# Gated feed-forward: the last products split between VectorE and GpSimd, and unread TensorE work at the last scale

### What is the reference?

```python
def act_qdq(x):
    scale = jnp.maximum(jnp.max(jnp.abs(x)) / qmax, 1e-12)
    return jnp.clip(jnp.round(x / scale), -qmax - 1.0, qmax) * scale
...
x = act_qdq(x)
up = act_qdq(x @ lpbq_dequant(w_up).T)          # 2048 x 768
gate = act_qdq(x @ lpbq_dequant(w_gate).T)
sig = fixed_qdq_u16(jax.nn.sigmoid(gate))
gate = act_qdq(gate * sig)
o = act_qdq(gate * up)
return o @ lpbq_dequant(w_down).T               # 2048 x 256
...
x = x + jnp.tanh(g_ffn[0]) * _L0_ffn_ref(_layernorm(x, axis=-1), ...)
```

### Which lines change?

Of the six gated products VectorE keeps the tiles 0, 2 and 4. For these ScalarE writes the rounded `up` tile into the two PSUM tensors `sc`, and VectorE multiplies in two halves, with `up` from PSUM and the gate's integers from SBUF. GpSimd makes the tiles 1, 3 and 5: it subtracts the constant from `up`, from two of the gate tiles too (ScalarE does it for the third), and multiplies; VectorE still takes all six maxima. After the last scale VectorE rounds the first half of tile 0 itself, ScalarE rounds tiles 1 to 4, and the second half of tile 0 comes last. TensorE makes four products of 512 columns of `w_dn` after the fifth of the six maxima (counted over all scales, the last but one) and three behind the last scale's products, into a bank that is overwritten later and that nobody reads. The last store but one takes three token tiles, and a fifth store takes the last one.

```diff
@@ -50,7 +50,10 @@
 WEIGHTS_AT = [i for i in range(1, STEPS) if i % TT not in (2, 9)][:2 * W_STEPS]
 TURNED_AT = [36, 37, 38, 39, 48, 49, 50, 51]
 LAYERNORM_AT = [36, 37, 40, 44, 48, 50]
-ACT_ROUNDS = [0, 1, 3, 4]
+ACT_ROUNDS = [1, 2, 3, 4]
+POOL_PRODUCTS = [1, 3, 5]
+DVE_PRODUCTS = [0, 2, 4]
+AWAKE = (4, 3)
 X, GATE, UP, GS, OUT = range(5)
...
@@ -420,10 +426,11 @@
             sp.wait_ge(desk_full, desk_before(PAIRS, "Ob3'") + 1)
             sp.dma_start(wd_nat[:, :, :].rearrange("p (o a) m -> p o (a m)", o=M // P),
                          w_down.rearrange("(o p) m -> p o m", p=P)).then_inc(wf_in[2], 16)
-            for c in range(4):
-                sp.wait_ge(dn_free, 4 * c + 4)
-                sp.dma_start(out_v[:, 4 * c:4 * c + 4, :], xacc[:, 4 * c:4 * c + 4, :]).then_inc(y_out, 16)
-            sp.wait_ge(y_out, 64)
+            stored = [0, 4, 8, 12, 15, TOK]
+            for j0, j1 in zip(stored, stored[1:]):
+                sp.wait_ge(dn_free, j1)
+                sp.dma_start(out_v[:, j0:j1, :], xacc[:, j0:j1, :]).then_inc(y_out, 16)
+            sp.wait_ge(y_out, 80)
         @block.gpsimd
...
@@ -526,6 +533,19 @@
                 pool.wait_ge(sg_ready, it + 1)
                 nc.gpsimd.tensor_scalar(int_s[it % 2], sig[it % 2], SIG, 0.0, ALU.mult, ALU.add).then_inc(s_int, 1)
+            for k, it in enumerate(POOL_PRODUCTS):
+                pool.wait_ge(u_rnd, k + 1)
+                nc.gpsimd.tensor_scalar(up[:, it, :], up[:, it, :], -ROUND, 1.0, ALU.add, ALU.mult).then_inc(u_int, 1)
+            for k, it in enumerate(POOL_PRODUCTS):
+                g = gate[:, it, :]
+                pool.wait_ge(u_int, k + 1)
+                if k < 2:
+                    pool.wait_ge(gs_rnd, k + 1)
+                    nc.gpsimd.tensor_scalar(g, g, -ROUND, 1.0, ALU.add, ALU.mult).then_inc(gs_whole, 1)
+                    pool.wait_ge(gs_whole, k + 1)
+                else:
+                    pool.wait_ge(gs_last, 1)
+                nc.gpsimd.tensor_tensor(g, up[:, it, :], g, ALU.mult).then_inc(o_made_pool, 1)
         @block.scalar
...
@@ -708,15 +728,43 @@
                 nc.scalar.activation(sig[it % 2], int_a[it % 2], ACT.Sigmoid,
                                      scale=scb[:, GATE, 0:1]).then_inc(sg_ready, 1)
             act.wait_ge(gm_ready, 3)
-            for it in range(FT):
+            def round_up_psum(k):
+                it = DVE_PRODUCTS[k]
+                for h in range(2):
+                    if k:
+                        act.wait_ge(o_half, 2 * (k - 1) + h + 1)
+                    nc.scalar.activation(sc[h][:, :], up[:, it, h * 2 * CHUNK:(h + 1) * 2 * CHUNK], ACT.Copy,
+                                         bias=ROUND, scale=scb[:, UP, 1:2]).then_inc(u_psum, 1)
+            def round_gs(k):
+                g = gate[:, POOL_PRODUCTS[k], :]
+                nc.scalar.activation(g, g, ACT.Copy, bias=ROUND, scale=scb[:, GS, 1:2]).then_inc(gs_rnd, 1)
+            def int_gs(k):
+                if k >= 2:
+                    act.wait_ge(o_half, 2 * (k - 1))
+                nc.scalar.activation(int_b[k % 2], gate[:, DVE_PRODUCTS[k], :], ACT.Copy,
+                                     scale=scb[:, GS, 1:2]).then_inc(gs_int, 1)
+            round_up_psum(0)
+            for it in POOL_PRODUCTS:
                 nc.scalar.activation(up[:, it, :], up[:, it, :], ACT.Copy, bias=ROUND,
                                      scale=scb[:, UP, 1:2]).then_inc(u_rnd, 1)
             act.wait_ge(gm_ready, 4)
-            for it in range(1, FT):
-                if it >= 2:
-                    act.wait_ge(o_made, it - 1)
-                nc.scalar.activation(int_b[it % 2], gate[:, it, :], ACT.Copy, scale=scb[:, GS, 1:2])\
-                  .then_inc(gs_int, 1)
+            round_gs(0)
+            int_gs(1)
+            round_up_psum(1)
+            round_gs(1)
+            int_gs(2)
+            round_up_psum(2)
+            round_gs(2)
+            act.wait_ge(gs_rnd, 3)
+            g = gate[:, POOL_PRODUCTS[2], :]
+            nc.scalar.activation(g, g, ACT.Copy, bias=-ROUND).then_inc(gs_last, 1)
             act.wait_ge(gm_ready, 5)
             for it in ACT_ROUNDS:
                 nc.scalar.activation(gate[:, it, :], gate[:, it, :], ACT.Copy, bias=ROUND,
...
@@ -1038,28 +1086,50 @@
             global_scales(3, GS, GS + 1)
             nc.vector.tensor_scalar(int_b[0], gate[:, 0, :], scb[:, GS, 1:2], None, ALU.mult).then_inc(gs0_int, 1)
             dve.wait_ge(gs0_int, 1)
-            for it in range(FT):
-                g = gate[:, it, :]
-                dve.wait_ge(u_rnd, it + 1)
-                if it:
-                    dve.wait_ge(gs_int, it)
-                nc.vector.scalar_tensor_tensor(out=g, in0=up[:, it, :], scalar=ROUND, in1=int_b[it % 2],
-                                               op0=ALU.subtract, op1=ALU.mult).then_inc(o_made, 1)
-                dve.wait_ge(o_made, it + 1)
-                lane_maxima(OUT, it, g)
+            def product_half(k, h):
+                cols = slice(h * 2 * CHUNK, (h + 1) * 2 * CHUNK)
+                dve.wait_ge(u_psum, 2 * k + h + 1)
+                if k:
+                    dve.wait_ge(gs_int, k)
+                nc.vector.scalar_tensor_tensor(out=gate[:, DVE_PRODUCTS[k], cols], in0=sc[h][:, :], scalar=ROUND,
+                                               in1=int_b[k % 2][:, cols], op0=ALU.subtract, op1=ALU.mult)\
+                  .then_inc(o_half, 1)
+            for k in range(3):
+                for h in range(2):
+                    product_half(k, h)
+                dve.wait_ge(o_half, 2 * k + 2)
+                lane_maxima(OUT, DVE_PRODUCTS[k], gate[:, DVE_PRODUCTS[k], :])
+                if k:
+                    dve.wait_ge(o_made_pool, k)
+                    lane_maxima(OUT, POOL_PRODUCTS[k - 1], gate[:, POOL_PRODUCTS[k - 1], :])
+            dve.wait_ge(o_made_pool, 3)
+            lane_maxima(OUT, POOL_PRODUCTS[2], gate[:, POOL_PRODUCTS[2], :])
             largest(OUT, OUT + 1, 4 * FT, FT)
             nc.vector.tensor_tensor(unit[:, OUT:OUT + 1], sc1[:, UP, 0:1], sc1[:, GS, 0:1], ALU.mult)\
               .then_inc(gm_unit, 1)
             global_scales(4, OUT, OUT + 1)
             nc.vector.tensor_scalar(tgs[:, :], tg[:, 1:2], scb[:, OUT, 0:1], None, ALU.mult).then_inc(gm_unit, 1)
-            for it in range(FT):
-                g = gate[:, it, :]
+            def round_here(g, n):
+                nc.vector.tensor_scalar(g, g, scb[:, OUT, 1:2], ROUND, ALU.mult, ALU.add).then_inc(o_rnd2, 1)
+                dve.wait_ge(o_rnd2, n)
+            def quantised(g):
+                nc.vector.tensor_scalar(g, g, ROUND, None, ALU.subtract).then_inc(o_quant, 1)
+            halves = [gate[:, 0, h * 2 * CHUNK:(h + 1) * 2 * CHUNK] for h in range(2)]
+            round_here(halves[0], 1)
+            quantised(halves[0])
+            for it in range(1, FT):
                 if it in ACT_ROUNDS:
                     dve.wait_ge(o_rnd, ACT_ROUNDS.index(it) + 1)
                 else:
-                    nc.vector.tensor_scalar(g, g, scb[:, OUT, 1:2], ROUND, ALU.mult, ALU.add).then_inc(o_rnd2, 1)
-                    dve.wait_ge(o_rnd2, it + 1 - sum(1 for t in ACT_ROUNDS if t < it))
-                nc.vector.tensor_scalar(g, g, ROUND, None, ALU.subtract).then_inc(o_quant, 1)
+                    round_here(gate[:, it, :], 2)
+                quantised(gate[:, it, :])
+            round_here(halves[1], 3)
+            quantised(halves[1])
             dve.wait_ge(gm_unit, 4)
             for j in range(TOK):
                 dve.wait_ge(dn_full, j + 1)
...
@@ -1349,11 +1419,19 @@
                     find_scales(1, GATE, GATE + 1)
             find_scales(2, UP, UP + 1)
             find_scales(3, GS, GS + 1)
+            def stay_awake(count):
+                for _ in range(count):
+                    mm(ob[:, :], w_dn[:, 0, 0:P], w_dn[:, 0:2, :].rearrange("p a m -> p (a m)"))
+            pe.wait_ge(fg_free, 8 * FT)
+            pe.wait_ge(wd_free, N_DN)
+            pe.wait_ge(lane_max, 4 * FT - 1)
+            stay_awake(AWAKE[0])
             find_scales(4, OUT, OUT + 1)
-
-            pe.wait_ge(fg_free, 8 * FT)
+            stay_awake(AWAKE[1])
             pe.wait_ge(gm_ready, 5)
-            pe.wait_ge(wd_free, N_DN)
             def down(j, it):
                 last = mm(result(j), gate[:, it, j * P:(j + 1) * P], w_dn[:, it, :], it == 0, it == FT - 1)
...
@@ -1365,6 +1443,7 @@
                 pe.wait_ge(o_quant, it + 1)
                 for j in range(TOK // 2):
                     down(j, it)
+            pe.wait_ge(o_quant, FT + 1)
             for j in range(TOK // 2, TOK):
                 pe.wait_ge(dn_free, j - TOK // 2 + 1)
                 for it in range(FT):
```

(5 more changed lines are left out.)

### What did one profiled run look like?

One profiled execution on the slowest core, in us unless ns is written; L12 is line 12 of the kernel. 1 busy time (PEld: TensorE's weight loads), 2 busy tenths in 40 slices (PEclk: granted clock), 3 DMA queues, 4 the chain that ended last, 5 costly groups with the idle time before them and its releaser, 6 DMA issues.

```text
span 1413.8 us, 20450 instructions
## 1 busy us (share of the span) xinstructions
PE 1282.3 (91%) x7154; PEld 707.6 (50%) x7154; DVE 954.8 (68%) x1256; ACT 605.3 (43%) x740; POOL 972.6 (69%) x448
## 2 busy tenths in 40 slices
PE   5899999999999899999999999999998788699138
PEld 3555545554555455545554555555554334377137
DVE  5666667666766576667766667666766885668972
ACT  3344444444444344444444344444443334248730
POOL 6677787778777788788778777887787787302100
PEclk8899999999999999999999999999999999799669
DMA  4000000000000000000000000000001000000001
GB/s 121 8 5 1 1 12 5 1 1 13 5 1 1 4 16 1 1 1 16 1 1 2 17 1 1 1 16 1 1 1 46 5 1 1 23 0 0 0 0 60
DMA packets 24447, 13.99 MB, mean 10 GB/s; under 512 B 13962, under 2 KB 24076, under 8 KB 24332
## 3 DMA queue, kind: packets, MB, share of 16 engines
q1 hardware_dynamic: 24332, 12.53, 3.2%
HBM read 10.29 MB, written 2.10 MB: 9 GB/s over the span
## 4 chain that ended last, share of the span: by engine, by line
PE 63%; DVE 28%; issue 4%; ACT 2%; POOL 1%; SPq 1%; DMA 0%; DVEq 0%; POOLq 0%
PE scores L1074 19%; PE desk L1074 17%; PE ob L1074 15%; PE mb L1074 11%; DVE mx L753 11%; DVE desk L803 8%; DVE lanes L937 1%; DVE o_sb L806 1%; DVE xacc L787 1%; DVE gate L1046 1%; ACT up L712 1%; DVE gate L1019 1%; PE desk L1156 1%; DVE w_nat L830 0%; DMA w_q<-in_L_xattn_Wq 0%
## 5 line engine op out<-in xcount | busy, mean ns | idle before, releaser
L464 POOL TENSOR_TENSOR psum_p<-psum_p,ring 128x1024 f32<-128x1024 f32 (+1 forms) x350 | 834.0, 2383 | 145.0 <-ACT ring L630 110.5
L753 DVE TENSOR_REDUCE mx<-mb 128x2 f32<-128x804 f32 (+1 forms) x502 | 498.5, 993 | 300.8 <-PE mb L1074 300.2
L630 ACT ACTIVATE ring<-scores 128x1024 f32<-128x1024 f32 (+1 forms) x416 | 404.0, 1022 | 397.4 <-PE scores L1074 397.4
L1074 PE MATMUL ob<-ring,v_pair 128*64 128x512 f32 (+1 forms) x1664 | 405.9, 607 | 0.3 <-ACT o_sb L641 0.3
L1074 PE MATMUL mb<-k_hi,q_hi 64*128 64x402 f32 (+1 forms) x1004 | 215.7, 426 | 41.5 <-DVE mx L753 26.4
L1074 PEld LDWEIGHTS mb<-k_hi,q_hi 64*128 64x128 f32 x1004 | 94.4, 184 | 264.3 <-DVE mx L753 160.0
L1074 PEld LDWEIGHTS ob<-ring,v_pair 128*64 128x64 f32 (+1 forms) x1664 | 103.2, 136 | 176.2 <-issue 139.3
L1074 PE MATMUL scores<-q_hi,d_hi 64*128 64x512 f32 (+1 forms) x832 | 167.0, 397 | 0.0
L1074 PE MATMUL scores<-q_lo,d_hi 64*128 64x512 f32 (+1 forms) x832 | 165.9, 394 | 0.0
L1074 PE MATMUL scores<-q_hi,d_lo 64*128 64x512 f32 (+1 forms) x832 | 165.7, 393 | 0.0
L460 POOL TENSOR_TENSOR psum_p<-ring 128x1024 f32<-128x1024 f32 x32 | 75.8, 2368 | 97.7 <-ACT ring L630 85.3
(11 more groups left out here) (199 smaller groups left out, 1172.4 us busy)
## 6 DMA issues: line engine op xcount, KB each, us to landing
xacc<-in_x SPq DMA_DIRECT2D x4, 512.0 KB, 6.1
out<-xacc SPq DMA_DIRECT2D x4, 512.0 KB, 3.0
v_pair<-in_ctx SPq DMA_DIRECT2D x2, 768.0 KB
w_k<-in_L_xattn_Wk SPq DMA_DIRECT2D x16, 64.0 KB, 2.0
w_q<-in_L_xattn_Wq SPq DMA_DIRECT2D x16, 64.0 KB, 2.1
w_v<-in_L_xattn_Wv SPq DMA_DIRECT2D x16, 64.0 KB, 2.1
w_o<-in_L_xattn_Wo SPq DMA_DIRECT2D x8, 128.0 KB, 2.1
shift<-nmT SPq DMA_DIRECT2D x64, 2.0 KB
```

The source lines that it names most:

```text
L464: nc.gpsimd.tensor_tensor(acc, acc, ring[0:rows, i % RING, :], ALU.add).then_inc(added, 1)
L630: nc.scalar.activation(ring[0:rows, i % RING, :], sc[i % 2][0:rows, :], ACT.Exp, scale=SCALE)\
L753: nc.vector.tensor_reduce(mx[:, :, j, u], bank[:, :, 0:MPIECES[u][1]], AX.X, ALU.max)\
L1074: return nc.tensor.matmul(out_, lhsT, rhs, start=start, stop=stop, skip_group_check=onto)
```

### What were the times without the change?

| | before |
|---|---|
| device time, median of 3 | 1413.7 us (1413.38 to 1416.81) |
| the profiled execution's own time | 1415.61 us |
| span of its core | 1413.8 us |
| busy over the span: PE, DVE, ACT, POOL | 91%, 68%, 43%, 69% |
| ScalarE pass over 128x2048 (lines 712, 718, 722) | 1.99 us mean |
| GpSimd conversion of 128x2048, alone or beside a maximum (line 528) | 1.92 us; 3.68 us the one time that it ran beside a VectorE pass of two SBUF operands |
| VectorE subtraction of the constant, 128x2048 (line 1062) | 1.23 us mean |
| VectorE pass of one PSUM operand (lines 787, 1066) | 0.75 us for 128x512, 0.48 us for 128x256 |
| store of four token tiles, 512 KB, issue to landing | 3.0 us median |
| load of 128 KB, issue to landing | 2.1 us median |
| last VectorE pass of the residual | starts at 1409.92, takes 0.48 us |

### What was expected?

A chain of whole-tile passes, VectorE's six gated products and maxima, then the last scale, was taken to bound the kernel around the change. Gains 2.8 + 0.3 + 1.0 + 2.4 + 0.9 = 7.4 us gave 1406.3 us, range 1403.3 to 1409.9.

### What happened to the run time?

Run time stayed within half a per cent, down by 0.37%.

| | before | after |
|---|---|---|
| device time, median of 20 runs each | 1414.95 us (1410.79 to 1418.65) | 1409.26 us (1405.39 to 1415.2) |
| ratio after to before | | 0.9963, 95% interval 0.9951 to 0.9974 |
| span of the profiled execution | 1413.8 us | 1403.6 us |
| up scale copied into `scb` (end) | 1323.55 us | 1320.03 us |
| from there to the end | 90.25 us | 83.57 us |

The change makes the kernel 0.26% to 0.49% faster, 3.7 to 6.9 us. The two spans differ by 10.2 us, but 3.5 of that lie ahead of the copy of the up scale, in code that is the same in both. Everything that the change touches lies behind that copy. So I count from its end (written +), and there the gain is 6.68 us. The timed runs give less, 5.2 us by the ratio.

A forecast was written before the change was run, and what follows sets the result against it.

The forecast's parts named there:

- The step on the products: At the six gated products and maxima: with GpSimd's three products as the longer chain, the last maximum ends 5.0 us earlier.
- The strongest other way: At the gated products: VectorE's block GpSimd, 2.5 us lost twice, clock not rising, time 1413 us; no separate chance given.
- the first term of the sum: At the last scale: the four unread products end near 1357.2, so the scale's first product gains only 2.8 us.
- The other terms: After the scale's first product, gains: scale at full clock 0.3 us, down product's start 1.0, its first tile 2.4, last store 0.9.

### Why was the prediction right, and where a step of it missed?

**The outcome.** The kernel went from 1414.95 to 1409.26 us, ratio 0.9963 (0.9951 to 0.9974), 5.2 us; 1406.3 us was forecast, 7.4 us less than before, in a range of 1403.3 to 1409.9. So the direction was right, and the time lies 0.6 us inside the slow end of the range. From the end of the copy of the up scale, behind which everything differs, to the end of the kernel the traces show 6.68 us. The main cause is that three products on GpSimd let the last maximum end 4.70 us earlier; alone, in the kernel before, they shortened that time by 4.07 us (timed ratio 0.9978, 0.9964 to 0.9993). Everything else alone (the unread TensorE products, the rounding by halves, the smaller last store) shortened it by 4.05 us in a trace, but the timed runs of it, 0.9988 (0.9971 to 1.0006), don't rule out that it gains nothing. Together the two gave less than their sum, because the unread products, started after the fifth maximum, end later than the sixth: the scale's first product waits 3.16 us for them, where it waits 1.08 with the six products back on VectorE and the rest changed.

**The step on the products came out in size, but not by the reasons given.** A last maximum 5.0 us earlier was forecast, and it was 4.70. GpSimd was to be the longer chain, with VectorE waiting for it ahead of the last maximum. In the trace the two ended together: GpSimd's last product at 1349.21, and VectorE's fifth maximum at 1349.24, with the last one straight behind it. That they met is chance. GpSimd's product took 4.53 us, not the 4.8 estimated from twice a 128x1024 addition. And GpSimd's subtractions on `up` were expected to cost VectorE nothing. They ran while VectorE worked out the gate scale and stretched one 1x1 multiplication from 0.15 to 1.50 us and the conversion behind it from 1.29 to 2.10 us, so VectorE's first product began 10.99 us after the copy of the up scale instead of 8.72. With two of the three subtractions moved behind the gate scale both passes took 0.15 and 1.29 us again. The multiplication ended at 1328.02, as did the GpSimd subtraction beside it: even a pass of one element waited until the whole GpSimd pass had ended. The Trainium skill's page GPSIMD Engine Reference (§ 8 Key points) says that GpSimd shares its SBUF interfaces with VectorE and contends with instructions that have two SBUF inputs or run in a two-port mode. The trace agrees for the multiplication, which has two SBUF inputs and took 1.50 us.

**The strongest other way did not happen.** The fear was that VectorE's products would block GpSimd. With `up` read from PSUM a pair of halves took 2.36 us beside GpSimd's passes (no run has it without them; a whole product with both operands in SBUF took 2.29), and GpSimd's subtraction on a gate tile beside it 1.90 us, as alone. The three GpSimd products took 4.51 to 4.53 us, beside halves and maxima alike. Where the two engines held each other up it was GpSimd that blocked VectorE, ahead of the products.

**The step that missed is the first term of the sum: how long the unread products hold up the last scale.** It was forecast that the scale's first product would come 2.8 us earlier, the unread ones ending 2.2 us after `part` was ready. It came 1.58 us earlier, and `part` waited 3.16 us. The length of the unread products was not the miss: they took 5.57 us, 5.7 by the forecast. What failed is the distance between the fifth and the last maximum. The forecast had it at 3.3 us, a gap in which VectorE waits for GpSimd; in the trace VectorE took the last three maxima without a gap (6.76 us for three), so the unread products began only 2.14 us before the last maximum ended. The gap was gone because VectorE had started 2.27 us late, held up by GpSimd's subtractions. With two of them moved behind the gate scale the gap was there: VectorE waited 1.88 us ahead of the last maximum (1.22 because its fifth came sooner, 0.66 because GpSimd's last product came later), the unread products began 4.03 us before the end of the last maximum, and `part` waited 1.61 us. With the four products started one maximum earlier `part` waited only 0.54 us, and the end came 2.58 us sooner than in the changed kernel.

Without any unread products `part` waited 0.15 us and the end came 1.40 us sooner than with them, in one trace: 3.02 us for the scale and 0.62 for the start of the down product, against 0.40 of a slower scale, 1.75 of a first tile begun at half clock and 0.09 at the last store. The timed runs don't settle whether the unread products, so placed, cost or gain.

**The other terms held, one of them with luck.** The scale took 2.06 instead of 2.46 us (0.3 forecast, 0.40 measured). The down product started 1.03 us sooner after it (1.0 forecast), because half a tile is ready first and the three unread products end then; without them it started 1.65 us sooner. Its first tile, at full clock from its first pass where it started at half clock before, took 3.45 us instead of 5.84, 2.39 less (2.4 forecast). The last store, 128 KB instead of 512, ended 2.12 us after VectorE's last pass instead of 3.40: 1.28 us where 0.9 was forecast, since it landed in 1.7 us and the estimate rested on a 128 KB load of 2.1. That 0.38 made up for a third of the 1.22 us that the first term fell short.

**What stays open.** The traces give 6.68 us, and 6.19 against a second trace of the kernel before (89.76 - 83.57); the timed runs give 5.2 us, with 3.7 to 6.9 as bounds. Both figures of the traces lie within the bounds, and the runs don't settle which is nearer: the time ahead of the changed code alone moved by 9.2 us between traces. The traces' gain is the larger in all five kernels that were also timed, by 0.8 to 2.4 us; with the second trace of the kernel before it would be 0.5 less, and the cause of the rest is not known. The order of the five is the same by both. The rounding by halves and the smaller store were not run by themselves; their shares are read from the traces.

### What carries over to other kernels?

Work that only keeps TensorE's clock up should end before the result that TensorE is waiting for, and its length has to be counted at the clock at which it starts: here 5.57 us of it, most of them at half clock, started 2.14 us ahead of that result and cost 3.0 us at the scale. When a piece of work is moved to GpSimd, look at which small VectorE passes run beside it: here a 1x1 step with two SBUF operands waited for a whole GpSimd pass, and the chain behind it with it. And where executions differ ahead of the change by more than the change is worth, measure from the last common event of the two traces.

### What did the runs show of the hardware?

- A VectorE pass of one element with two SBUF operands took 1.50 us instead of 0.15 beside a GpSimd subtraction over 128x2048, and ended when that ended, in all four traces in which the two met. A maximum over SBUF took 2.29 us beside GpSimd as without it, and a product of one PSUM and one SBUF operand 2.36 us for two halves. The other way round, GpSimd's subtraction took 2.92 us instead of 1.90 when VectorE's conversion had begun 0.12 us before it.
- GpSimd's product of two 128x2048 float tensors took 4.53 us and VectorE's, of a float and an integer tensor, 2.29. The Trainium skill's page GPSIMD Engine Reference (§ 3.1 Elementwise) puts GpSimd at about twice VectorE's time for a two-input pass of this size; the trace agrees, 1.98.
- From the start of TensorE's work to its full clock it took about 3.0 us (unread products one maximum earlier), 3.4 (none), 3.8 (the change), 4.1 (all six products back on VectorE), 4.5 (two subtractions moved), 4.7 and 3.7 (two traces of before) and 6.0 us (GpSimd's products alone), read from the granted clock. Between the two traces of before, and between before and GpSimd's products alone, it made 0.5 and 0.6 us of difference in the first tiles of otherwise equal down products.
- After the unread products the granted clock stayed at 1.00 through the scale, in which TensorE was busy for 0.91 us of 2.00 (1355 to 1357).
